# A transformer layer: the last 512 queries of a core attended in two blocks of 256

## The chip, the cores and the metric

The kernel runs on 8 cores of one Trainium2 chip. Each core has four of the 32 sequences and works alone; nothing passes between cores. The time is that of the slowest core, in microseconds (us) of the device. A core has a TensorE for matmuls (PE), a VectorE (DVE), a ScalarE (ACT), a GpSimd (POOL) and a SyncE (SP), whose queue issues most DMAs; each works through its own instructions in order and waits for the others by semaphores.

## The reference, cut to what matters

```
x = encodings                                # [32, 2048, 1024], float32
y = layernorm(x)
qkv = y @ attn_w.T + attn_b                  # 16 heads of 64
scores = k . q / 8                           # per head, k index i, q index j
scores = where(i <= j, scores, -10000)       # causal
probs = softmax(scores over k)
x = x + (probs . v) @ out_w.T + out_b
z = layernorm(x)
s = z @ Win + bin_                           # 64 features
h = relu(s[..., None] * W1 + b1)             # 16 inner values a feature
g = einsum('btmh,mh->btm', h, W2) + b2
x = x + g @ Wout + bout
```

## The kernel before, in words

A core treats its 8192 tokens in 16 stages of 512 (`i` = 0 to 15; `QB` = 512). Stage `i` belongs to sequence `i // 4`, and its queries see the keys of all stages of that sequence up to it, so stage 15, the last, has 16 key tiles of 128, of which the last four hold the diagonal.

Attention of a stage goes head by head in rounds (`rounds_of`, line 37), each of four key tiles: two slots of 1024 PSUM columns, a slot being two tiles by 512 queries. A round's scores (step S, line 569) are matmuls of 64 rows; the even and the odd key tile use different halves of the array and run side by side. ACT takes the exponential of a slot (line 766) into `s_probs`; on the round with the diagonal, GpSimd multiplies each slot by a triangle (line 840). Step A (line 592) multiplies the probabilities by `s_v`, 65 columns a product (64 and the sum), 16 products a full round and 10 in the diagonal one, all into one bank `psO`. After the last round of a head VectorE takes a reciprocal and multiplies (lines 687 and 691); the next head's first product waits for that. Each pair of heads is transposed by DMA into `s_ct` (step CT, line 505).

Beside attention stands the work of chains, 8 matmuls of 512 columns into one bank `psF`: QK and V (the projections of this and the next stage), OP (output projection, for row `t` of 128 tokens and half `r`), SC (the input product of the FFN, 128 features) and FC (the feature product, which sums the relus by a 0/w2 matrix `s_fmat` to 64 features); WO (output of the FFN) is one matmul a token row and half. The epilogue of stage `i` (OP, layer norm, T2 transposes, SC, 8 relus RE on ACT at line 780, FC, WO, store) runs beside attention of stage `i + 1`. GpSimd adds the output bias to each residual row half (XB, line 848), VectorE adds chain results (line 729), takes statistics (LS, line 702) and normalizes (LN, line 716), ACT makes the standard deviation (LR, lines 773 and 775). LXR loads a residual row (line 485), and the row's buffer is the one from which the stage before stores its output.

The order of all steps is written by a planner, `plan` (line 180), that every engine then follows in its own queue. It puts, for each round m, the scores of round m + 1, then some parts of chains (2 matmuls each), then the products of round m. It takes as many parts as a pace says: the stage's TensorE work spread evenly over its ScalarE work, with constants for the length of each. `tokens` (line 48) lists a stage's chains in order and hangs the small steps of the other engines (LS, LN, XB and so on) behind chains. In the last of each four stages three score slots are in use and chains have one bank; elsewhere two slots and three banks. After the last stage's attention the epilogue of stage 15 stands alone, with SC, RE and FC in two passes of 256 tokens.

## Time and profile before

| | |
|---|---|
| median of 3 runs | 1867.79 us (1863.86, 1867.79, 1983.38) |
| profiled execution | 1862.89 us; span of its slowest core 1861.2 us |
| spans of the 8 cores | 1851.9 to 1861.2 us |
| granted TensorE clock, mean | 0.971 to 0.976 |
| PE busy | 1649.8 us, 89% |
| ACT busy | 1289.6 us, 69% |
| DVE busy | 790.3 us, 42% |
| POOL busy | 492.6 us, 26% |
| busy tenths of PE in the last 8 of 40 slices | 9 9 9 9 8 9 6 5 |
| PE clock in the last 4 slices, tenths | 9 9 7 6 |
| chain that ended last | PE 62%, ACT 12%, DVE 8%, DMA 5% |

The span runs from the first to the last instruction of the core; the profiled execution's own time has 1.7 us more around it. A slice is 46.5 us long. The whole epilogue of the last stage lies in the last one and a bit.

### The profile page before, as it was taken

What the parts mean: (1) busy time and instruction counts of PE and PEld (TensorE: products, weight loads), DVE (VectorE), ACT (ScalarE), POOL (GpSimd) and SP (SyncE); (2) the same over time, 40 slices, a digit from 0 to 9 for tenths busy, and PEclk for the clock granted to TensorE, in tenths of its full rate; (3) what the DMA queues carried; (4) which work ended last, traced back from release to release, by engine and by line L of the source; (5) the groups of instructions that cost most, each with busy time, mean ns of one, the idle gap of its engine ahead of it and who ended that gap; (6) DMA issues with size and microseconds to landing.
All of it is one profiled execution on the core that took longest, in us unless ns stands there. A gap on an engine that the chain in (4) does not pass through costs nothing.

```text
span 1861.2 us, 39955 instructions; the slowest of 8 cores (1851.9 to 1861.2 us)
## 1 busy us (share of the span) xinstructions
PE 1649.8 (89%) x15511; PEld 825.8 (44%) x15778; DVE 790.3 (42%) x1640; ACT 1289.6 (69%) x1738; POOL 492.6 (26%) x665
## 2 busy tenths in 40 slices
PE   3779999999899999999899999999999999998965
PEld 1334445444444445444444444445444444444522
DVE  3423435443374434444364524454255533531324
ACT  0235787888836687878845688878965678778951
POOL 0222323131142413113142423213124322313101
PEclk9989999999999999999999999999999999999976
DMA  7784455252265635244163727244246544522123
GB/s 149 129 149 107 100 128 119 65 142 50 66 168 121 140 104 124 42 134 101 44 152 91 187 59 164 62 123 97 38 123 124 158 94 128 95 65 72 23 71 107
DMA packets 332299, 196.18 MB, mean 105 GB/s; under 512 B 289039, under 2 KB 305423, under 8 KB 332112
## 3 DMA queue, kind: packets, MB, share of 16 engines
q1 hardware_dynamic: 326656, 184.64, 41.8%
q0 software_dynamic: 4656, 8.92, 3.2%
q8 instruction: 126, 2.06, 0.5%
q14 instruction: 61, 0.50, 0.1%
q10 hardware_dynamic: 800, 0.05, 0.0%
HBM read 85.00 MB, written 33.55 MB: 64 GB/s over the span
## 4 chain that ended last, share of the span: by engine, by line
PE 62%; ACT 12%; DVE 8%; issue 7%; DMA 5%; SPq 3%; POOL 2%; DVEq 0%; ACTq 0%; POOLq 0%
PE psS L537 20%; PE psF L537 17%; PE psS L569 12%; PE psO L592 11%; ACT s_probs L766 8%; ACT s_ct L780 4%; DVE s_xln L716 3%; SPq L517 2%; DMA s_xr<-x 2%; DVE s_st L702 1%; DMA s_xl<-x 1%; DMA s_xlnT<-s_xln 1%; POOL s_probs L840 1%; POOL s_xr L848 1%; DVE s_combn L691 1%
## 5 line engine op out<-in xcount | busy, mean ns | idle before, releaser
L766 ACT ACTIVATE s_probs<-psS 128x1024 bf16<-128x1024 f32 (+2 forms) x1280 | 1063.4, 901 | 421.1 <-PE psS L569 417.6
L840 POOL TENSOR_TENSOR s_probs<-s_probs,s_tril 128x256 bf16<-128x256 bf16 x512 | 335.6, 676 | 1266.5 <-ACT s_probs L766 1266.1
L592 PEld LDWEIGHTS psO<-s_v,s_probs 128*128 128x128 bf16 x8704 | 349.3, 98 | 199.1 <-issue 56.3
L592 PE MATMUL psO<-s_v,s_probs 128*128 128x65 bf16 x8704 | 376.1, 194 | 32.6 <-DVE s_combn L691 22.6
L569 PE MATMUL psS<-s_q,s_k 64*128 64x512 bf16 (+3 forms) x1280 | 357.5, 352 | 16.0 <-ACT s_probs L766 8.7
L569 PE MATMUL psS<-s_qx,s_k 64*128 64x512 bf16 (+3 forms) x1280 | 357.7, 352 | 13.8 <-ACT s_probs L766 13.0
L537 PE MATMUL psF<-s_xlnT,s_wqk 128*128 128x512 bf16 x910 | 241.1, 387 | 35.9 <-DMA s_xlnT<-s_xln 26.0
L537 PE MATMUL psS<-s_xlnT,s_wqk 128*128 128x512 bf16 x1010 | 257.9, 383 | 8.9 <-issue 5.1
L687 DVE RECIPROCAL s_rc<-psO 128x4 f32<-128x4 f32 x256 | 44.9, 175 | 329.6 <-PE psO L592 328.4
L537 PEld LDWEIGHTS psS<-s_xlnT,s_wqk 128*128 128x128 bf16 x1064 | 95.0, 98 | 142.8 <-issue 46.4
L537 PEld LDWEIGHTS psF<-s_xlnT,s_wqk 128*128 128x128 bf16 x984 | 85.7, 99 | 160.9 <-issue 71.8
L848 POOL TENSOR_TENSOR s_xr<-s_xr,s_ob 128x512 f32<-128x512 f32 x128 | 147.1, 1171 | 27.9 <-DMA s_xr<-x 27.8
L537 PE MATMUL psS<-s_ow,s_ct 128*128 128x512 bf16 x532 | 133.7, 387 | 7.0 <-DVE s_xr L729 3.5
L537 PE MATMUL psS<-s_wv,s_xlnT 128*128 128x512 bf16 x500 | 126.2, 385 | 13.8 <-DMA s_wv<-wv_r 8.9
L537 PE MATMUL psF<-s_wv,s_xlnT 128*128 128x512 bf16 x460 | 122.1, 387 | 14.5 <-DMA s_xlnT<-s_xln 10.0
L729 DVE TENSOR_TENSOR s_xr<-psF,s_xr 128x512 f32<-128x512 f32 x126 | 86.5, 687 | 87.5 <-PE psF L537 61.7
L729 DVE TENSOR_TENSOR s_xr<-psS,s_xr 128x512 f32<-128x512 f32 x130 | 88.3, 682 | 79.0 <-PE psS L537 34.1
L537 PE MATMUL psF<-s_ow,s_ct 128*128 128x512 bf16 x425 | 111.8, 381 | 5.5 <-issue 5.2
L780 ACT ACTIVATE s_ct<-s_xln,s_b,s_w 128x512 bf16<-128x512 f32 (+1 forms) x136 | 99.5, 794 | 23.0 <-DVE s_xln L736 22.9
L691 DVE TENSOR_TENSOR s_combn<-psO,s_rc 128x256 bf16<-128x256 f32 x256 | 108.7, 424 | 9.3 <-DVE s_rc L687 0.5
L569 PEld LDWEIGHTS psS<-s_q,s_k 64*128 64x128 bf16 x1280 | 80.4, 94 | 47.9 <-ACT s_probs L766 19.4
L569 PEld LDWEIGHTS psS<-s_qx,s_k 64*128 64x128 bf16 x1280 | 80.4, 94 | 43.6 <-ACT s_probs L766 24.5
(67 smaller groups left out, 1007.7 us busy)
## 6 DMA issues: line engine op xcount, KB each, us to landing
s_xr<-x SPq DMA_DIRECT2D x66, 512.0 KB, 5.5
out<-s_xr SPq DMA_DIRECT2D x64, 512.0 KB, 3.1
s_xl<-x SPq DMA_DIRECT2D x62, 512.0 KB, 4.7
s_qx<-s_q SPq DMA_DIRECT2D x256, 64.0 KB, 2.0
s_k<-s_kst SPq DMA_DIRECT2D x512, 32.0 KB, 1.9
s_wqk<-wqk_p POOLq DMA_DIRECT2D x8, 512.0 KB, 7.6
s_wv<-wv_r POOLq DMA_DIRECT2D x4, 512.0 KB, 7.7
s_ct<-s_combn SPq DMA_TRANSPOSE x128, 2.6
```

The source lines that it names most:

```text
L517: e.dma_start(dst[64 * par:64 * par + 64, :, hd, :], src[64 * hd:64 * hd + 64, :, par, :]).then_inc(k_in[u], 16)
L537: mm = e.matmul(psF[f][0:rows, 0:mv.shape[-1]], lhs(c), mv, start=c == 0, stop=c == 7, skip_group_check=True)
L569: mm = e.matmul(psS[:, o:o + nq], s_k[lo:lo + 64, ko:ko + 128], q[lo:lo + 64, u * QB + q0:u * QB + q0 + nq], start=True, stop=True, skip_g ...
L592: mm = e.matmul(psO[:, t * 65:(t + 1) * 65], P[:, o:o + 128], s_v[:, (kt * NH + h) * 65:(kt * NH + h + 1) * 65], start=first and j == 0 an ...
L687: w.on(e.reciprocal(rc, ov[:, :, 64:65]), attended, a + 1).then_inc(recipd, 1)
L691: w.on(e.tensor_tensor(dst, ov[:, :, 0:64], rc.broadcast_to([128, 4, 64]), ALU.mult), recipd, head + 1).then_inc(normed, 1)
L716: norm = e.tensor_scalar(s_xln[a][b % 2][:, h * 512:(h + 1) * 512], src[:, h * 512:(h + 1) * 512], s_mv[a][:, b * 2:b * 2 + 1], s_rs[a][:, ...
L729: w.on(e.tensor_tensor(xr, psF[bank[key]], xr, ALU.add), *filled(key)).then_inc(free[bank[key]], 1)
L766: w.on(e.activation(s_probs[(a % 2) * 2 + j][:, c0:c1], psS[:, o + c0:o + c1], AF.Exp, bias=0.0, scale=0.125), scored, 2 * a + j + 1).then ...
L780: e.activation(s_ct[i % 2][:, a * QB + tk.start:a * QB + tk.stop], s_s[i][:, tk], AF.Relu, bias=s_b1[:, a:a + 1], scale=s_w1[:, a:a + 1]). ...
L840: w.on(e.tensor_tensor(dg, dg, tri, ALU.mult), expd, 2 * a + j + 1).then_inc(masked, 1)
L848: e.tensor_tensor(s_xr[a][:, c], s_xr[a][:, c], s_ob[:, c], ALU.add).then_inc(biased, 1)
```

## The change

Stage 15's 512 queries are attended in two blocks of 256 (`blocks`), all 16 heads of the first, then all 16 of the second. A slot of 1024 columns now holds four key tiles by 256 queries, that is four score matmuls of 256 columns, so a head has two rounds in each block. Only one slot in two rounds needs a mask. The first block sees 14 key tiles, the second 16. For stage 15 the number of slots, of exponentials and of products of 65 columns is what it was.

The steps beside these rounds are now listed by hand in `last_tokens`, for three parts: block one has V and QK of stage 15 and most of OP of stage 14; block two has the rest of stage 14's epilogue and OP of stage 15 for rows 0 and 1; after it come SC, FC, WO of rows 0 and 1 and the whole epilogue of rows 2 and 3. `LAGS` makes the planner hold back SC, FC and WO until some time after what they use. The residual rows 0 and 1 of stage 15 go to the buffers `s_xl`, which are free by then, so they are loaded early.

In all stages FC loads 128 columns of `s_fmat` instead of 64 (the next chunk's columns fill the upper half, whose results nobody reads), and each of its 8 matmuls waits for its own relu instead of for all of them.

```diff
+def blocks(nst):
+
+    return [(i, 0, 4) for i in range(nst - 1)] + [(nst - 1, 0, 2), (nst - 1, 2, 2)]
+
+
+def slots_of(i, t0, nt):
+
+    past = 4 * (i % NG) + t0
+    out = []
+    if nt == 4:
+        for k in range(0, past, 2):
+            out.append(Slot(((0, k, 0, 0, 512), (1, k + 1, 512, 0, 512)), 0, 1024, None))
+        out.append(Slot(((0, past, 0, 0, 512), (1, past + 1, 512, 128, 384)), 0, 896, (0, 512, 0)))
+        out.append(Slot(((0, past + 2, 256, 256, 256), (1, past + 3, 512, 384, 128)), 256, 640, (256, 256, 0)))
+        return out
+    q = t0 * 128
+    for k in range(0, past - past % 4, 4):
+        out.append(Slot(tuple((n % 2, k + n, 512 * (n % 2) + 256 * (n // 2), q, 256) for n in range(4)),
+                        0, 1024, None))
+    diag = ((0, past, 256, q, 256), (1, past + 1, 768 if past % 4 else 512, q + 128, 128))
+    if past % 4:
+        out.append(Slot(((0, past - 2, 0, q, 256), (1, past - 1, 512, q, 256)) + diag, 0, 896, (0, 512, 256)))
+    else:
+        out.append(Slot(diag, 256, 640, (256, 256, 0)))
+    return out
+
+
+def rounds_of(blk, nst):
+    i, t0, nt = blocks(nst)[blk]
+    slots = slots_of(i, t0, nt)
+    return [Round(blk, i, t0, nt, h, n == 0, n + 2 == len(slots), slots[n:n + 2])
+            for h in range(NH) for n in range(0, len(slots), 2)]
+
+
+LATE = 7
+LAGS = (("SC", "OP", 7.5), ("FC", "SC", 12.0), ("WO", "FC", 1.0))
...
+def last_tokens(part, nst):
...
+    if part == 0:
+        for t in range(4):
+            chain("V", st, t, 1, [("LXR", epi, t, 0)] + [("XB", epi, t, h) for h in range(2)])
+        for u in range(LATE, 8):
+            for k in range(2):
+                chain("QK", st, u, k)
+        C[-1][5].extend([("LXR", st, 0, 0), ("LXR", st, 1, 0)])
+        sides = ([], [("LS", epi, 1, 0), ("XB", st, 0, 0)],
+                 [("XB", st, 0, 1)], [("LS", epi, 1, 1), ("LR", epi, 1, 0)],
+                 ln(epi, 0), ln(epi, 1) + [("LS", epi, 1, 2), ("XB", st, 1, 0), ("XB", st, 1, 1)])
+        for n, side in enumerate(sides):
+            chain("OP", epi, n // 2, n % 2, side)
+        return C, H
+    if part == 1:
+        relu = [("RE", epi, j, 0) for j in range(8)]
+        chain("OP", epi, 3, 0)
+        chain("OP", epi, 3, 1, [("LS", epi, 1, 3), ("LR", epi, 1, 1)])
+        chain("OP", st, 0, 0, ln(epi, 2))
+        chain("OP", st, 0, 1, ln(epi, 3) + [("LS", st, 1, 0)])
+        chain("OP", st, 1, 0)
+        chain("SC", epi, 0, 0, relu[0:2])
+        chain("OP", st, 1, 1, [("LS", st, 1, 1), ("LR", st, 1, 0)] + relu[2:6])
+        chain("FC", epi, 0, 0, ln(st, 0) + relu[6:8])
+        C[-2][5].extend(relu[6:8])
+        del C[-1][5][2:]
+        for n in range(8):
+            t, r = divmod(n, 2)
+            H.append(("WO", epi, t, r, 8, (ln(st, 1) if n == 0 else [("LXR", st, t, 0)] if r and t >= 2 else [])))
+        chain("SC", st, 0, 0, [("XB", st, t, h) for t in (2, 3) for h in range(2)] +
+              [("RE", st, j, 0) for j in range(8)])
+        chain("FC", st, 0)
+        for t in range(2):
+            for r in range(2):
+                H.append(("WO", st, t, r, 10, []))
+        return C, H
+    chain("OP", st, 2, 0)
+    chain("OP", st, 2, 1, [("LS", st, 1, 2)])
+    chain("OP", st, 3, 0)
+    chain("OP", st, 3, 1, [("LS", st, 1, 3), ("LR", st, 1, 1)] + ln(st, 2) + ln(st, 3))
+    chain("SC", st, 1, 0, [("RE", st, j, 1) for j in range(8)])
+    chain("FC", st, 1)
+    for t in (2, 3):
+        for r in range(2):
+            H.append(("WO", st, t, r, 6, []))
+    return C, H
 
...
 
 def round_us(r):
 
-    even = EVEN[r[0] % NG]
-    if r[4]:
+    even = EVEN[r.i % NG]
+    if r.nt < 4:
+        streams = sum(max(p[4] for p in s.pieces[k:k + 2]) for s in r.slots for k in range(0, len(s.pieces), 2))
+        products = sum(r.t0 + r.nt - p[3] // 128 for s in r.slots for p in s.pieces)
+        return 0.19 + streams / 2400, products * 0.029, sum(0.08 + 0.000836 * (s.c1 - s.c0) for s in r.slots)
+    if r.last:
         return 0.576, 10 * 0.029, 1.20 + even * 0.642
     return 0.688, 16 * 0.029, 1.842
...
+        begun = clock
...
+        def take_short(forced=False):
+            nonlocal nh, spent, clock
+            if nh < len(H) and H[nh][4] <= nc_ and (forced or ready(H[nh])):
...
+        def ready(tok):
+            for kind, after, lag in LAGS if i >= nst - 1 else ():
+                if tok[0] == kind and clock < ended_at.get((after, tok[1]), -99.0) + lag:
+                    return False
+            return True
+
...
+            if not forced and not at and not ready(C[nc_]):
+                return False
+            clock += PART * MM_US
+            if at + PART == 8:
+                ended_at[C[nc_][0], C[nc_][1]] = clock
...
+            clock = max(clock + work[m], begun + acted - exps[m])
...
-        s_fmat = sb("s_fmat", [128, 8 * 64], BF16)
+        s_fmat = sb("s_fmat", [128, 9 * 64], BF16)
```

```diff
-                    w.wait_ge(relud, relus(i, a))
+                    def features(c):
+                        w.wait_ge(relud, relus(i, a) - 7 + c)
+                        return s_fmat[:, c * 64:c * 64 + 128]
...
+        def row(i, t):
+            return s_xl[t] if i == nst - 1 and t < 2 else s_xr[t]
...
-                    w.wait_ge(ct_in[k], 64 * (i + 1))
+                    w.wait_ge(ct_in[k], 64 * (i + 1 + (i == nst - 1 and a >= 2)))
```

How instructions move, first on GpSimd. These are all of its rows from the last stage on, before; L840 is a mask, L848 a bias add:

```order
L840 TENSOR_TENSOR s_probs<-s_probs,s_tril 128x2x128 x22
L848 TENSOR_TENSOR s_xr<-s_xr,s_ob 128x512 x8
L840 TENSOR_TENSOR s_probs<-s_probs,s_tril 128x2x128 x30
L848 TENSOR_TENSOR s_xr<-s_xr,s_ob 128x512 x8
```

and now, where L975 is the mask and L984 the bias add:

```order
L975 TENSOR_TENSOR s_probs<-s_probs,s_tril 128x2x128 x22
L984 TENSOR_TENSOR s_xr<-s_xr,s_ob 128x512 x2
L975 TENSOR_TENSOR s_probs<-s_probs,s_tril 128x2x128
L984 TENSOR_TENSOR s_xr<-s_xr,s_ob 128x512 x2
L975 TENSOR_TENSOR s_probs<-s_probs,s_tril 128x2x128
L984 TENSOR_TENSOR s_xr<-s_xr,s_ob 128x512 x2
L975 TENSOR_TENSOR s_probs<-s_probs,s_tril 128x2x128 x2
L984 TENSOR_TENSOR s_xr<-s_xr,s_ob 128x512 x2
L975 TENSOR_TENSOR s_probs<-s_probs,s_tril 128x2x128 x5
L984 TENSOR_TENSOR s_xl<-s_xl,s_ob 128x512
L975 TENSOR_TENSOR s_probs<-s_probs,s_tril 128x2x128
L984 TENSOR_TENSOR s_xl<-s_xl,s_ob 128x512
```

The eight adds of stage 14's rows stood in one piece behind the first masks of the stage; now they stand in pairs with masks between, and the first adds of stage 15 follow in block one.

Second, TensorE (PE) at the end of attention, before. L592 is a value product, L630 WO, L537 a chain matmul:

```order
L592 MATMUL psO<-s_v,s_probs 128x65 x10
L630 MATMUL psF<-s_wout,s_g 128x512 x4
L537 MATMUL psS<-s_ow,s_ct 128x512 x16
L537 MATMUL psF<-s_ow,s_ct 128x512 x8
L537 MATMUL psS<-s_ow,s_ct 128x512 x16
L537 MATMUL psF<-s_ow,s_ct 128x512 x8
L537 MATMUL psS<-s_ow,s_ct 128x512 x16
L537 MATMUL psF<-s_ct,s_win 128x256 x8
L537 MATMUL psS<-s_ct,s_fmat 64x256 x8
L630 MATMUL psS<-s_wout,s_g 128x512
L630 MATMUL psF<-s_wout,s_g 128x512
L630 MATMUL psS<-s_wout,s_g 128x512 x2
```

and now, where L724 is a value product, L764 WO and L670 a chain matmul:

```order
L724 MATMUL psO<-s_v,s_probs 128x65 x15
L670 MATMUL psF<-s_ct,s_win 128x256 x8
L670 MATMUL psS<-s_ct,s_fmat 128x256 x8
L764 MATMUL psS<-s_wout,s_g 128x512
L764 MATMUL psF<-s_wout,s_g 128x512
L764 MATMUL psS<-s_wout,s_g 128x512 x2
L670 MATMUL psF<-s_ow,s_ct 128x512 x8
L670 MATMUL psS<-s_ow,s_ct 128x512 x16
L670 MATMUL psF<-s_ow,s_ct 128x512 x8
L670 MATMUL psS<-s_ct,s_win 128x256 x8
L670 MATMUL psS<-s_ct,s_fmat 128x256 x8
```

Behind the last products stood four WO and eight OP chains; now SC, FC and WO of the first 256 tokens come first, then four OP chains, then SC and FC of the others.

Third, TensorE in block one, one head (L701 a score matmul, L670 a chain of the output projection, L724 the products):

```order
L670 MATMUL psF<-s_ow,s_ct 128x512 x4
L724 MATMUL psO<-s_v,s_probs 128x65 x16
L701 MATMUL psS<-s_q,s_k 128x256
L701 MATMUL psS<-s_qx,s_k 128x256
L701 MATMUL psS<-s_q,s_k 128x256
L701 MATMUL psS<-s_qx,s_k 128x256
L701 MATMUL psS<-s_q,s_k 128x256
L701 MATMUL psS<-s_qx,s_k 128x256
L701 MATMUL psS<-s_q,s_k 128x256
L701 MATMUL psS<-s_qx,s_k 128x256
L670 MATMUL psF<-s_ow,s_ct 128x512 x4
L724 MATMUL psO<-s_v,s_probs 128x65 x11
```

A round has four pairs of 256 columns, or a shorter one with the diagonal, and 16 or 11 products.

## Rows read from the trace of the kernel before

**Rows 1.** Busy time by window: us, busy of each engine (instructions), clock, DMA.
```profile
1710.00:1769.00 59.00, 54.83 (x710) 30.02 (x720) 17.84 (x40) 58.90 (x73) 11.65 (x18) 1.00 0.16 25
```

**Rows 2.** Waits from 1686 to 1807: engine, who for whom, us, times, longest.
```profile
ACT s_probs L766 <- PE psS L569: 16.0, 7, 6.7
...
PE psF L537 <- DMA s_ct<-s_xln: 8.1, 1, 8.1
...
PE psF L537 <- ACT s_ct L780: 5.9, 1, 5.9
...
ACT s_rs L773 <- DVE s_mv L705: 1.5, 1, 1.5
```

**Rows 3.** Timeline (start, us, engine, instruction, idle before): GpSimd, TensorE, ScalarE, early last stage.
```profile
1682.08 8.94 POOL L848 TENSOR_TENSOR s_xr<-s_xr,s_ob 128x512 f32<-128x512 f32 x8 [2.29 <-DMA s_xr<-x]
...
1691.69 0.97 PE L592 MATMUL psO<-s_v,s_probs 128*128 128x65 bf16 x10 [5.60 <-POOL s_probs L840]
...
1696.58 60.57 ACT L766 ACTIVATE s_probs<-psS 128x1024 bf16<-128x1024 f32 x72 [1.39 <-PE psS L569]
```

**Rows 4.** Groups by shape, 1686 to 1807: busy, mean ns, idle before; exponentials.
```profile
L766 ACT ACTIVATE s_probs<-psS 128x1024 bf16<-128x1024 f32 x84 | 80.3, 1065 | 15.2 <-PE psS L569 15.2
...
L766 ACT ACTIVATE s_probs<-psS 128x896 bf16<-128x896 f32 x14 | 13.4, 960 | 0.8 <-PE psS L569 0.8
...
L766 ACT ACTIVATE s_probs<-psS 128x384 bf16<-128x384 f32 x14 | 7.6, 544 | 0.0
```

**Rows 5.** Timeline of TensorE, two rounds of the last stage.
```profile
1737.65 0.39 PE L569 MATMUL psS<-s_q,s_k 64*128 64x512 bf16 x1
...
1738.14 0.60 PE L537 MATMUL psF<-s_ow,s_ct 128*128 128x512 bf16 x2
...
1748.06 0.39 PE L569 MATMUL psS<-s_q,s_k 64*128 64x512 bf16 x1
...
1748.29 0.38 PE L569 MATMUL psS<-s_q,s_k 64*128 64x512 bf16 x1
...
1748.60 0.60 PE L537 MATMUL psF<-s_ow,s_ct 128*128 128x512 bf16 x2
1749.04 0.64 PE L592 MATMUL psO<-s_v,s_probs 128*128 128x65 bf16 x16
1749.62 0.39 PE L569 MATMUL psS<-s_q,s_k 64*128 64x512 bf16 x1
```

**Rows 6.** Groups by line, whole span: weight loads of products and feature product.
```profile
L592 PEld LDWEIGHTS psO<-s_v,s_probs 128*128 128x128 bf16 x8704 | 349.3, 98 | 199.1 <-issue 56.3 <-POOL s_probs L840 15.9 <-ACT s_probs L766 0.6
...
L537 PEld LDWEIGHTS psS<-s_ct,s_fmat 128*64 128x64 bf16 x104 | 10.6, 118 | 30.7 <-issue 24.5
```

**Rows 7.** Timeline of all engines, from the last value product on.
```profile
1805.47 0.35 PE L592 MATMUL psO<-s_v,s_probs 128*128 128x65 bf16 x3 [0.23 <-POOL s_probs L840]
...
1810.97 5.60 PE L537 MATMUL psS<-s_ow,s_ct 128*128 128x512 bf16 x15 [0.22 <-issue]
...
1831.69 0.69 DVE L729 TENSOR_TENSOR s_xr<-psS,s_xr 128x512 f32<-128x512 f32 x1 [0.62 <-PE psS L537]
...
1835.85 2.66 SPq L498 DMA_TRANSPOSE s_ct<-s_xln  x2
...
1845.78 1.89 PE L537 MATMUL psF<-s_ct,s_win 128*128 128x256 bf16 x8
...
1848.28 4.04 ACT L780 ACTIVATE s_ct<-s_xln,s_b,s_w 128x256 bf16<-128x256 f32 x8 [7.17 <-DVE s_xln L736]
...
1852.46 1.89 PE L537 MATMUL psS<-s_ct,s_fmat 128*64 128x256 bf16 x8 [4.80 <-ACT s_ct L780]
...
1856.85 1.28 DVE L729 TENSOR_TENSOR s_xr<-psS,s_xr 128x512 f32<-128x512 f32 x2
```

**Rows 8.** The transposed tile's view, 1765 to 1862: transposes from issue to landing.
```profile
DMA to landing us min/median/max: 2.4/3.1/3.3
```

**Rows 9.** The page's DMA issues: KB each, us to landing.
```profile
s_xr<-x SPq DMA_DIRECT2D x66, 512.0 KB, 5.5
```

204 lines of the change are left out of this document (113 added, 91 removed).

## The prediction

> **What bounds the kernel now.** I read the busy table of the page first: PE is busy for 89% of the span, ACT for 69%, and the slices show PE at 9 almost throughout, but falling to 8, 9, 6, 5 at the end, with the granted clock down to 0.7 and 0.6. So the body is TensorE's, and the end is nobody's. The change touches the body in one small thing only (the feature product); the rest of it lies in the last stage (its attention runs from about 1671 us) and in what follows. There I went by busy time per window, then by waits, then by the timeline of one engine at a time.
>
> In the undisturbed middle of the last stage ACT is busy for 58.9 of 59 us [rows 1]. Nine heads, 72 exponentials, take 60.6 us there [rows 3], so 6.73 us a head. PE keeps up: a round of four score matmuls, two chain matmuls and 16 value products is 1.56 us from one score matmul to the next [rows 5]. **The last stage is bound by ScalarE wherever nothing stalls it.** What stalls it is seen in the waits: ACT waits 16.0 us for scores and 1.5 us for a variance [rows 2], 17.5 us in all. Three places make them. GpSimd adds the bias to all four rows of tokens in one piece, 8.9 us, with the masks queued behind it, so PE stands 5.6 us for a mask and ACT behind it [rows 3]. PE waits 8.1 us at the input product SC for a transposed row, and 5.9 us at the feature product FC for the relus [rows 2]; both stand in PE's queue ahead of the next scores.
>
> Then the end: the last value product begins at 1805.47 and is done 0.35 later, at 1805.8 [rows 7]. From there to 1861.2 nothing but the epilogue of 512 tokens is left: 55.4 us. Its links: 15 of the 64 output-projection matmuls at the half clock in 5.60 us, layer norm, transposes, then two passes of SC, 8 relus, FC and WO one behind the other [rows 7].
>
> **The change, part by part.**
>
> *Exponentials.* A head was six slots of 1024 columns, one of 896, one of 384. It is now three of 1024 and one of 384 in the first block, three of 1024 and one of 896 in the second: the same eight instructions. From the lengths 1065, 960 and 544 ns [rows 4] I take the differences (0.105 and 0.521), which with 6.73 a head give 0.92 us for a full slot, 0.815 and 0.40. So ACT needs 3.16 us a head in block one, 3.57 in block two. Cost: nothing.
>
> *TensorE in block one.* A round's scores take 0.54 us up to the chain matmul, the round with the diagonal 0.49; 16 products take 0.58, so 11 take 0.40; a chain matmul is 0.22 [rows 5]. That is 2.01 us a head. The order gives block one 48 parts of two chain matmuls, 6 matmuls a head, 1.32 us. Each slot of 1024 is now two pairs of 256 columns instead of one of 512: the same columns streamed, but one more pair, 3 a head here (112 in the stage). What a pair more costs isn't in the trace. Below: nothing, since the two loads of a pair start together and 16 loads of 98 ns mean [rows 6] are issued within 0.58 us. Above: one whole load, 0.098. I take 0.02, the gap between two pairs (0.23 from pair to pair [rows 5] less 0.21 of stream), because the products are the nearest row; that is 0.06. Sum 3.39 against ACT's 3.16: **PE becomes the bound of block one by 0.23 us a head, 3.7 us.** In block two PE has 2.2 for attention and four chain matmuls and half a WO a head, about 3.2 against 3.57: ACT stays ahead.
>
> The Trainium skill ("TensorE: Matmul & The Clock Gate", section "LDWEIGHTS (loading the stationary operand)") speaks against the change here: a load takes as long as its columns need at 1.2 GHz whatever the rows, 107 ns for 128 columns, which is as much as 256 columns stream. By that price the 112 pairs would add up to 12 us and the sum below would end near 1848. The trace's 98 ns mean [rows 6] agrees with its size and shows no cost in the products, so I keep 0.02.
>
> *The stalls.* The bias adds of stage 14 now come two at a time with masks between (1.1 us each by [rows 3], so 2.2 us in gaps of 2.5 between two masks of 0.65). One pair comes right behind its load, which lands 5.5 us after issue [rows 9], so I keep 1 us of loss. SC and FC come some four rounds behind what they wait for; a transpose lands 3.1 us after issue [rows 8], four rounds are over 6 us: both PE waits go. The relus themselves, ACT work, stay. ACT takes the variance of rows 0 and 1 of the last stage early (0.5 us) and now has three places where it can wait for one, where it had one wait of 1.5: I put 1.5 more. A burst of six relus leaves PE idle and so at a lower clock for some rounds, 1 us. The stage's sum: 17.5 - 3.7 - 1 - 2 - 1 = **9.8 us gained**; ends 3 and 17.
>
> *Twice as many head ends.* Each has a reciprocal and a multiply on VectorE, and the next head's first product waits for them; PE has a round's scores (0.54) and chain matmuls (0.44) to do meanwhile. I cost it at nothing; if a layer-norm piece stands ahead on VectorE, up to 0.7 us, which in block two ACT's lead covers.
>
> *The end.* T is the end of the last product. PE goes into SC of the first 256 tokens at once, at the full clock: half of the 1.89 of [rows 7], T+1.1. Relus start 0.6 later (1845.78+1.89 to 1848.28) and take 4.0: T+5.8. FC now waits relu by relu, so only its last matmul is left, 0.5 instead of 1.9+0.1: T+6.3. The output rows: from FC's end (1854.35) to the last add's end (1858.13) is 3.8 us, and the bank of the first OP chain is free 1.3 before: T+8.8. The last column transpose is held behind the load of row 3, which waits for a store, but lands well before that. 32 OP matmuls: 15 in 5.60, 17 at 0.22: T+18.1. From the last add (1831.69) to the first transpose 4.2, to the second 1.3, landing 3.1 [rows 7, 8]: T+26.7. SC and the step to the relus 2.5, relus 4.0, FC's rest 0.5, to the last add 3.8, and store to the end (1858.13 to 1861.2) 3.1: T+40.6. Against 55.4: **14.8 us gained.** Ends: 17.6 (full clock in SC and OP) and 11 (half clock for all 32 matmuls, 3.6 more).
>
> *Feature product over 128 columns.* 136 loads of 118 ns become like the 98 ns ones [rows 6], 20 ns each, 2.7 us if all of it counts, nothing if hidden. I take 1. The Trainium skill ("Weight-path perf modes — Fast Weight Load (FWL) and DoubleRow", same page) has fast loads only at 128 columns; the two rows agree in direction, and by its factor of two the gain would still be under 136 x 0.06 = 8 us, an estimate that the 98 ns row doesn't bear out.
>
> **Sum.** 9.8 + 14.8 + 1 = 25.6 us off the profiled execution's 1862.9: 1837.3. That execution lies below all three runs shown (1863.9, 1867.8, and a disturbed 1983.4); against the median it is 4.9 low, against the lower one 1. I put the changed kernel's median 2 us above its sum: **1839**.
>
> **Rivals.**
> (a) *Block one gives the stage's gain back.* The extra pairs cost a load each (48 x 0.08 = 3.8 us more in block one), the bias adds delay masks twice (3 us), and the head ends wait for VectorE (2 us). Against it: products overlap their loads. For it: PE's margin in block one is negative already. Stage gain about 1, time 1848. The load-time rule of the skill above would lead here.
> (b) *Everything goes.* No PE bound in block one, all waits gone, full clock at the end: 17 + 17.6 + 2.7 = 37 us, 1826 on the profile's basis, 1828 as a median. For it: the planner balances the two engines; against: 0.23 us a head.
> (c) *Slower than before.* One psO bank serves all heads, and each head and block now ends with the chain: last exponential, mask (0.65), products, reciprocal, multiply, next head's product, and only then the scores two rounds on. It closes twice as often, 32 times over half as many rounds. If ACT, which can run one round ahead, idles over 25.6/32 = 0.8 us at each, the gain is gone; with 1.2 us, one VectorE piece and a late mask together, it is 38 us and 1877. Against it: the same chain closes 16 times today without a visible ACT wait in [rows 1], with about 0.3 us to spare, as ACT has 1.3 to 1.8 us of work in hand.
> (d) *The change doesn't do what it says.* The order shows the chains where the words put them, so this keeps no chance of its own.
>
> **How the numbers follow.** Forecast (1831 to 1845) 0.65; (a) 0.18; (b) 0.12; (c) 0.05. The range of 8 in 10 runs from 1829, near (b), to 1851, past (a). Two per cent, about what a measurement of this kernel can tell from no change, is 37 us: only (b) reaches below 1830.4, only the worse part of (c) above 1905. Faster 0.12, within 0.86, slower 0.02.
>
> **What would show it.** Right: ACT busy over 95% from 1690 to the last exponential; no PE wait over 2 us at SC or FC; the last product near 1796; about 41 us from there to the end; in block one a pitch of 3.4 us a head with ACT idle about 0.2. Wrong: a pitch over 3.6 in block one (the pair cost), PE waits for GpSimd's masks above 1 us behind a bias add, PE waiting for the multiply at head ends, or a clock of 0.5 through the last 32 OP matmuls. A last stage that starts other than before would mean that the feature product did more than I gave it.

## The result, and the profile of the changed kernel

The changed kernel takes 1843.4 us (median of 4 runs, 1842.4 to 1847.9), against 1865.8 for the kernel before on the same chip: a ratio of 0.9889, 95% interval 0.9865 to 0.9914, so 1.1% faster. (Some executions of every kernel are disturbed and take longer; ratios here and below leave them out, medians don't, and where the two disagree, as for tail_op_first, the ratio counts.) The profiled execution took 1842.4, with spans of 1823.8 to 1840.9 us on the eight cores. The forecast was 1839, in a range of 1829 to 1851. The time is in the range; the way to it is not the one that was forecast, and most of what follows is about that.

The page of the profile after, its busy times and slices (busy time of an engine, busy tenths, granted clock in tenths):

```profile
PE 1685.3 (92%) x16002; PEld 836.3 (45%) x16002; DVE 794.9 (43%) x1673; ACT 1291.1 (70%) x1738; POOL 493.5 (27%) x665
PE   3789999999899999999999999999999999999875
PEclk9899999999999999999999999999999999999986
```

PE's last slices now read 8, 7, 5, where they read 8, 9, 6, 5. To see where the time came from, I cut every core's trace at three instants and took medians over the eight cores: the reciprocal on VectorE that ends the last head of stage 14, the last reciprocal of all, which follows the last product at once, and the end. Such a triple stands with each run below as its marks, in the order of the table's columns.

| us, medians of 8 cores | up to stage 14's last head | last stage | from its last reciprocal to the end | span |
|---|---|---|---|---|
| before | 1666.3 | 134.0 | 55.3 | 1854.9 |
| after | 1662.0 | 133.1 | 39.6 | 1836.5 |
| gained | 4.3 | 0.9 | 15.7 | 18.4 |
| forecast | 1 | 9.8 | 14.8 | 25.6 |

Each column has its own medians, so they don't add up: the three gains make 20.9 us against 18.4 for the span. The profiled executions differ by 20.5 us (1862.9 and 1842.4).

The end came close to the forecast. The last stage gained almost nothing, and the stages ahead of it gained more than they were given. Core 0 of after, its slowest, busy time by window (block one, block two, the end):

```profile
core 0: us, PE busy (x) PEld busy (x) DVE busy (x) ACT busy (x) POOL busy (x), PEclk, DMA share, GB/s
1666.00:1729.00 63.00, 56.34 (x756) 32.95 (x754) 20.32 (x54) 53.55 (x68) 24.05 (x28) 0.97 0.29 79
1729.00:1799.00 70.00, 56.26 (x807) 34.11 (x808) 26.74 (x67) 60.89 (x72) 10.95 (x16) 0.93 0.18 51
1799.00:1840.90 41.90, 22.18 (x76) 7.91 (x72) 14.70 (x28) 8.57 (x18) 4.52 (x4) 0.64 0.31 102
```

ScalarE is busy for 85% of block one and 87% of block two, where over 95% was forecast. What it waits for is in the waits of the last stage (core 0, 1670 to 1800 us; engine, line, what it waited for: total us, times, longest):

```profile
engine line waited for: us in total, times, longest us
ACT s_probs L901 <- PE psS L701: 13.1, 13, 2.7
PE psS L701 <- ACT s_probs L901: 7.0, 5, 4.4
PE psO L724 <- DVE s_combn L827: 6.8, 8, 2.4
PE psO L724 <- POOL s_probs L975: 5.8, 6, 2.8
ACT s_rs L908 <- DVE s_mv L841: 2.9, 3, 1.5
```

The waits at SC and FC of [rows 2] are gone, as forecast. In their place stand three others: the multiply that ends a head (8 times), masks (6 times), and scores that wait for ScalarE, of which one is 4.4 us long. The timeline shows the worst of each. **The mask** (start us, duration, engine, line, operation, count, idle before and its releaser):

```profile
1674.61 2.26 POOL L984 TENSOR_TENSOR s_xr<-s_xr,s_ob 128x512 f32<-128x512 f32 x2 [3.38 <-DMA s_xr<-x]
1676.83 0.67 POOL L975 TENSOR_TENSOR s_probs<-s_probs,s_tril 128x256 bf16<-128x256 bf16 x1
1677.55 0.35 PE L724 MATMUL psO<-s_v,s_probs 128*128 128x65 bf16 x3 [2.75 <-POOL s_probs L975]
1678.48 1.41 ACT L901 ACTIVATE s_probs<-psS 128x1024 bf16<-128x1024 f32 x2 [2.70 <-PE psS L701]
```

GpSimd stood 3.38 us for the residual row, because the bias adds come right behind the load; the mask was queued behind both adds, PE behind the mask and ScalarE behind PE. The old chain of 8.94 us [rows 3] is shorter, not gone. **A head's end:**

```profile
1727.05 1.24 DVE L852 TENSOR_SCALAR s_xln<-s_xr,s_mv,s_rs 128x512 bf16<-128x512 f32 x2
1728.21 1.27 DVE L838 BATCH_NORM_STATS2 s_st<-s_xr 128x6 f32<-128x512 f32 x2
1729.52 0.21 DVE L841 BATCH_NORM_AGGREGATE s_mv<-s_st 128x2 f32<-128x12 f32 x1
1729.65 0.12 DVE L823 RECIPROCAL s_rc<-psO 128x2 f32<-128x2 f32 x1
1729.80 0.29 DVE L827 TENSOR_TENSOR s_combn<-psO,s_rc 128x128 bf16<-128x128 f32 x1
1730.23 0.65 PE L724 MATMUL psO<-s_v,s_probs 128*128 128x65 bf16 x16 [2.41 <-DVE s_combn L827]
1731.25 1.94 ACT L901 ACTIVATE s_probs<-psS 128x1024 bf16<-128x1024 f32 x2 [2.30 <-PE psS L701]
```

The reciprocal and multiply take 0.4 us and stand behind 2.7 us of layer norm. **The relus:**

```profile
1770.41 4.32 ACT L915 ACTIVATE s_ct<-s_xln,s_b,s_w 128x512 bf16<-128x512 f32 x6
1775.69 0.39 PE L701 MATMUL psS<-s_qx,s_k 64*128 64x256 bf16 x1 [4.40 <-ACT s_probs L901]
```

PE comes back at the half clock (granted clock in the column before the last two):

```profile
1681.00:1773.10 92.10, 80.94 (x1148) 48.14 (x1145) 33.90 (x89) 82.29 (x102) 23.22 (x30) 1.00 0.16 42
1773.10:1783.40 10.30, 7.33 (x58) 3.81 (x59) 0.46 (x2) 8.92 (x11) 1.33 (x2) 0.50 0.00 0
```

The clock falls to 0.50 (1.2 GHz) inside the idle stretch, which runs from 1771.3 to 1775.7, and is back at 1.00 (2.4 GHz) at 1783.4. The 0.97 of block one is a single stretch too, 3.4 us at 0.50 from 1677.6 on, around the late mask. Between the two the clock is 1.00 for 92 us, through waits of up to 2.4 us.

Where nothing stalls, block one ran at 3.15 to 3.40 us a head, one head at 3.89 (3.39 forecast), and in it two pairs of 256 columns start 0.11 us apart, with no visible step for the load. The end of the same core, to set beside [rows 7]:

```profile
1798.72 0.39 PE L724 MATMUL psO<-s_v,s_probs 128*128 128x65 bf16 x7 [1.04 <-POOL s_probs L975]
1798.95 1.03 PE L670 MATMUL psF<-s_ct,s_win 128*128 128x256 bf16 x8
1800.60 4.04 ACT L915 ACTIVATE s_ct<-s_xln,s_b,s_w 128x256 bf16<-128x256 f32 x8 [2.68 <-DVE s_xln L872]
1804.86 1.17 SPq L637 DMA_TRANSPOSE s_ct<-s_combn  x1
1808.36 3.57 PE L670 MATMUL psF<-s_ow,s_ct 128*128 128x512 bf16 x8 [0.50 <-DMA s_ct<-s_combn]
1818.28 0.69 DVE L865 TENSOR_TENSOR s_xr<-psF,s_xr 128x512 f32<-128x512 f32 x1 [0.76 <-PE psF L670]
1826.74 1.86 PE L670 MATMUL psS<-s_ct,s_win 128*128 128x256 bf16 x8 [8.49 <-DMA s_ct<-s_xln]
1829.22 4.04 ACT L915 ACTIVATE s_ct<-s_xln,s_b,s_w 128x256 bf16<-128x256 f32 x8 [8.13 <-DVE s_xln L872]
1836.86 0.68 DVE L865 TENSOR_TENSOR s_xr<-psF,s_xr 128x512 f32<-128x512 f32 x1
```

With T = 1799.1, the end of the last product: SC at T+0.9, relus at T+5.5, FC at T+6.1 (a relu takes 0.5, and the last matmul alone is left behind it), the start of OP for rows 2 and 3 at T+9.3, the start of its last add at T+19.2, the transposes landed by T+27.6, the last add done at T+38.4, the end at T+41.8. The forecast had T+1.1, 5.8, 6.3, 8.8, 18.1, 26.7, 37.5 and 40.6. No instant is off by over 1.2 us.

### The profile page after: what moved, and what is told of

The parts are those of the page before. It is cut to its first block, busy times and chain, and to the rows that moved or that the text cites. A ratio compares the mean times of both kernels' runs of the same rounds, so it can differ in the third digit from the quotient of the medians.

```text
span 1840.9 us, 40861 instructions; the slowest of 8 cores (1823.8 to 1840.9 us)
## 1 busy us (share of the span) xinstructions
PE 1685.3 (92%) x16002; PEld 836.3 (45%) x16002; DVE 794.9 (43%) x1673; ACT 1291.1 (70%) x1738; POOL 493.5 (27%) x665
## 3 DMA queue, kind: packets, MB, share of 16 engines
q1 hardware_dynamic: 326912, 184.64, 40.4%
## 4 chain that ended last, share of the span: by engine, by line
PE 65%; ACT 10%; DVE 8%; issue 5%; DMA 5%; SPq 5%; POOL 1%; DVEq 0%; ACTq 0%; POOLq 0%
PE psS L670 21%; PE psF L670 19%; PE psS L701 13%; PE psO L724 11%; ACT s_probs L901 7%; DVE s_xln L852 3%; ACT s_ct L915 3%; SPq L650 2%; DVE s_st L838 2%; DMA s_xl<-x 1%; DVE s_combn L827 1%; DMA s_xr<-x 1%; DMA s_wv<-wv_r 1%; DVE s_xr L865 1%; DMA s_xlnT<-s_xln 1%
## 5 line engine op out<-in xcount | busy, mean ns | idle before, releaser
L975 POOL TENSOR_TENSOR s_probs<-s_probs,s_tril 128x256 bf16<-128x256 bf16 x512 | 336.1, 676 | 1260.2 <-ACT s_probs L901 1259.9
L724 PEld LDWEIGHTS psO<-s_v,s_probs 128*128 128x128 bf16 x8704 | 351.4, 98 | 197.6 <-issue 57.9
L724 PE MATMUL psO<-s_v,s_probs 128*128 128x65 bf16 x8704 | 375.7, 194 | 35.2 <-DVE s_combn L827 28.0
L701 PE MATMUL psS<-s_qx,s_k 64*128 64x512 bf16 (+2 forms) x1392 | 357.8, 338 | 19.0 <-ACT s_probs L901 18.6
L701 PE MATMUL psS<-s_q,s_k 64*128 64x512 bf16 (+2 forms) x1392 | 357.7, 337 | 16.9 <-ACT s_probs L901 10.2
L670 PE MATMUL psF<-s_xlnT,s_wqk 128*128 128x512 bf16 x984 | 255.4, 388 | 23.7 <-DMA s_xlnT<-s_xln 23.5
L670 PE MATMUL psS<-s_xlnT,s_wqk 128*128 128x512 bf16 x1064 | 267.8, 383 | 2.4 <-DMA s_wqk<-wqk_p 2.4
L823 DVE RECIPROCAL s_rc<-psO 128x4 f32<-128x4 f32 (+1 forms) x272 | 47.1, 173 | 335.7 <-PE psO L724 334.7
L670 PEld LDWEIGHTS psS<-s_xlnT,s_wqk 128*128 128x128 bf16 x1064 | 95.0, 98 | 141.8 <-issue 44.7
L670 PEld LDWEIGHTS psF<-s_xlnT,s_wqk 128*128 128x128 bf16 x984 | 86.1, 99 | 159.8 <-issue 70.6
L984 POOL TENSOR_TENSOR s_xr<-s_xr,s_ob 128x512 f32<-128x512 f32 x124 | 143.0, 1172 | 21.7 <-DMA s_xr<-x 21.6
L670 PE MATMUL psS<-s_wv,s_xlnT 128*128 128x512 bf16 x536 | 134.0, 387 | 6.9 <-DMA s_wv<-wv_r 6.9
L670 PE MATMUL psF<-s_wv,s_xlnT 128*128 128x512 bf16 x488 | 129.0, 391 | 8.8 <-DMA s_xlnT<-s_xln 7.7
L670 PE MATMUL psF<-s_ow,s_ct 128*128 128x512 bf16 x496 | 129.2, 385 | 0.6 <-DMA s_ct<-s_combn 0.5
L670 PE MATMUL psS<-s_ow,s_ct 128*128 128x512 bf16 x528 | 129.6, 384 | 0.0
L827 DVE TENSOR_TENSOR s_combn<-psO,s_rc 128x256 bf16<-128x256 f32 (+1 forms) x272 | 111.2, 409 | 9.4
L701 PEld LDWEIGHTS psS<-s_qx,s_k 64*128 64x128 bf16 x1392 | 89.3, 94 | 49.5 <-ACT s_probs L901 29.9
L701 PEld LDWEIGHTS psS<-s_q,s_k 64*128 64x128 bf16 x1392 | 89.3, 94 | 47.6 <-ACT s_probs L901 19.4
```

Source lines behind the costliest of these rows:

```text
L670: mm = e.matmul(psF[f][0:rows, 0:mv.shape[-1]], lhs(c), mv, start=c == 0, stop=c == 7, skip_group_check=True)
L701: mm = e.matmul(psS[:, o:o + nq], s_k[lo:lo + 64, ko:ko + 128], q[lo:lo + 64, u * QB + q0:u * QB + q0 + nq], start=True, stop=True, skip_g ...
L724: mm = e.matmul(psO[:, k * 65:(k + 1) * 65], P[:, o:o + 128], s_v[:, (kt * NH + r.h) * 65:(kt * NH + r.h + 1) * 65], start=opening, stop=r ...
L823: w.on(e.reciprocal(rc, ov[:, :, 64:65]), attended, a + 1).then_inc(recipd, 1)
L827: w.on(e.tensor_tensor(dst, ov[:, :, 0:64], rc.broadcast_to([128, nt, 64]), ALU.mult), recipd, head + 1).then_inc(normed, 1)
L975: w.on(e.tensor_tensor(dg, dg, tri, ALU.mult), expd, 2 * a + j + 1).then_inc(masked, 1)
```

## The experiments

Each ratio is to the kernel before, run on the same chip beside it, whose median was 1863.9 to 1866.0 us. The first four take the change apart.

**fc_only**: the kernel before with the change's feature product alone.

```diff
-    w.wait_ge(relud, relus(i, a))
-    chain(s, f, lambda c: s_fmat[:, c * 64:(c + 1) * 64], ..., rows=64)
+    def features(c):
+        w.wait_ge(relud, relus(i, a) - 7 + c)
+        return s_fmat[:, c * 64:c * 64 + 128]
+    chain(s, f, features, ...)
```

> The kernel before with the feature product alone changed: 128 columns of weights and a wait for each relu; the attention of the last stage undivided. Marks used, as medians over the cores: the reciprocal of the last head of stage 14 (before 1666.3 us, changed kernel 1662.0), from there to the last reciprocal (134.0 and 133.1), from there to the end (55.3 and 39.6). Theory 1: the 4.3 us by which the changed kernel reaches the last stage earlier come from the feature product. Then mark one is near 1662, the last stage stays at 134 less about 1, the end loses about 3 (two passes of 1.5), and the time is 1865.8 - 4 - 1 - 3, about 1858. Rival: they come from the scatter of the first stages' weight loads (1.4 us of them stand already at the end of stage 0) and from the planner's slightly shifted chain parts; then mark one is within 1.5 us of 1666 and the time is about 1862.

Measured: 1859.4 us, ratio 0.9957 (0.9933 to 0.9981), so 8 us gained, give or take 4.5. Marks: 1663.5, 132.9, 52.0.

**cols_only**: of that, the 128 columns without the waits relu by relu.

```diff
-    chain(s, f, lambda c: s_fmat[:, c * 64:(c + 1) * 64], ..., rows=64)
+    chain(s, f, lambda c: s_fmat[:, c * 64:c * 64 + 128], ...)
```

> The kernel before with 128 columns of feature weights and the one wait for all relus as it was. Theory 1 (the wider weight load is what speeds the stages): mark one as in the run with both, near 1662, the end unchanged at 55, time about 1861. Rival (the relu by relu wait does it, since a feature product no longer stands in TensorE's queue for the last relu): mark one stays near 1666, time about 1865. In both the end keeps 55.3 but for 0.3.

Measured: 1863.5 us, ratio 0.9998 (0.9986 to 1.0009). Marks: 1666.7, 133.6, 55.4, the same as before. The groups of the feature product and its loads, whole span, core 0, of cols_only (line, engine, operation, shapes, count | busy us, mean ns | idle before, releaser):

```profile
L537 PE MATMUL psS<-s_ct,s_fmat 128*128 128x512 bf16 x88 | 22.2, 380 | 4.2 <-ACT s_ct L781 4.2
L537 PE MATMUL psF<-s_ct,s_fmat 128*128 128x512 bf16 x32 | 9.5, 412 | 5.9 <-ACT s_ct L781 5.9
L537 PEld LDWEIGHTS psS<-s_ct,s_fmat 128*128 128x128 bf16 x104 | 9.2, 103 | 31.3 <-issue 24.2
```

And of fc_only:

```profile
L537 PE MATMUL psS<-s_ct,s_fmat 128*128 128x512 bf16 x88 | 22.2, 381 | 0.0
L537 PE MATMUL psF<-s_ct,s_fmat 128*128 128x512 bf16 x32 | 9.6, 409 | 1.3 <-ACT s_ct L783 1.3
L537 PEld LDWEIGHTS psS<-s_ct,s_fmat 128*128 128x128 bf16 x104 | 9.3, 99 | 22.7 <-issue 14.7
```

In both, a load of 128 columns takes about 100 ns, where one of 64 took 118 [rows 6]. That buys nothing. What the feature product gained is PE's idle time ahead of it: 4.2 and 5.9 us in cols_only, 0.0 and 1.3 in fc_only. The 5.9 us are one wait in the last stage, the one of [rows 2]; ahead of that stage stand the 4.2 us (waits of PE in cols_only, core 0, up to 1664 us):

```profile
PE psS L537 <- ACT s_ct L781: 4.2, 7, 0.9
```

The Trainium skill ("TensorE: Matmul & The Clock Gate", section "Weight-path perf modes — Fast Weight Load (FWL) and DoubleRow") has the fast load only for a full 128 columns; the direction is confirmed by these rows, while its measured factor of two shows neither in the mean nor, by cols_only, in the time.

**blocks_only**: the change without its feature product (64 columns, and FC waits for all eight relus).

```diff
-    def features(c): ...
-    chain(s, f, features, ...)
+    w.wait_ge(relud, relus(i, a))
+    chain(s, f, lambda c: s_fmat[:, c * 64:(c + 1) * 64], ..., rows=64)
```

> The changed kernel with the feature product as before: 64 columns, one wait for all relus. Theory 1: the blocks bring the end's gain less 3 us (two passes of 1.5), nothing ahead of the last stage: mark one near 1666, last stage 133 to 134, end near 42.5, time about 1850. Rival (the blocks or their planner help ahead of the last stage): mark one near 1662, time about 1846.

Measured: 1851.9 us, ratio 0.9921 (0.9896 to 0.9945). Marks: 1668.1, 132.7, 42.8. The two halves add up: 0.9957 x 0.9921 is 0.9878, and 0.9889 was measured. Part of the forecast's end (3.2 us of it, 42.8 against 39.6) is the feature product's. The first mark bears on it too: the three kernels without the waits relu by relu have it at 1666.3, 1666.7 and 1668.1 us, the nine whose stages 0 to 14 are the changed kernel's or fc_only's at 1660.5 to 1664.8. That spread of 4.3 us is also what a single first mark is worth.

**one_block_moved**: fc_only, one block as before, but with the stalls of the last stage taken out by moving steps, and the stage's chains taken 10% faster to make room for that.

```diff
+    if i == nst - 1: pace *= 1.1
...
+    if i == nst - 1 and nc_ and not at and n < len(flat) - 1:
+        gap = {"SC": 4, "FC": 5}.get(C[nc_][0], 0)
+        if n < done_at + gap:
+            return False
...
-    after(max(lead - 1, 0) + 2 * t + h if has_n else 0, ("XB", epi, t, h))
+    after(max(lead - 1, 0) + 2 * t + h if has_n else (t if i < nst else 0), ("XB", epi, t, h))
```

> No blocks: the last stage's 512 queries attended as before, with the new feature product, and only the causes of the three stalls moved: the bias adds of stage 14 in pairs behind four different chains, SC four rounds behind the last output projection chain, FC five rounds behind SC, the chains of the stage taken 10% faster to make room. It tells how much of the last stage's stalls was to be had without blocks. Theory 1 (the blocks of 256 bring new stalls that ate 15 us, so one block without the old ones is short): last stage about 134 - 14 = 120 us, and the end shorter by the four WO matmuls and the late residual rows that stood ahead of the output projection (about 6) and by 3 for the feature product, 46; time about 1840, as fast as the changed kernel. Rival (what holds the last stage at 133 is ScalarE or VectorE work that is there with one block too): last stage 128 or more, time about 1850.

Measured: 1843.0 us, ratio 0.9882 (0.9852 to 0.9912). Marks: 1660.7, 125.2, 48.2. So the stalls of [rows 2] were worth 7.7 us (132.9 less 125.2), as one block; the end is 3.8 us shorter than fc_only's besides, and the first mark 2.8 lower, within its scatter. A kernel without any blocks is as fast as the changed one. **If the changed kernel's last stage is slow by what was put beside its rounds, and not by their shape, then moving those steps must shorten it with the rounds as they are.** The next runs try that, one cause at a time, each on the changed kernel.

**dve_after_last**: in the last stage VectorE's layer-norm steps (statistics, normalizing) go behind the reciprocal and multiply where a head's last products come next.

```diff
+    for pos, s in enumerate(steps):
+        if s.kind in ("LS", "LN") and ahead[pos]:   # next A ends a head
+            held.append(s); continue
+        order.append(s)
+        if s.kind == "A":
+            order.extend(held); held = []
```

> The changed kernel, with one thing moved on VectorE alone, in the last stage: statistics and normalizing pieces that stood in its queue ahead of a head's reciprocal now stand behind that head's multiply. Theory 1 (the new stall is VectorE in front of the head ends, closed twice as often: TensorE waited 6.8 us for the multiply in the last stage of the changed kernel): TensorE's wait for the multiply falls under 2 us, the last stage goes from 133.1 to about 128, time 1838.5. Rival (ScalarE or the masks set the pace and the waits only move to them, or the variance on ScalarE is late instead, since it waits for the statistics): the last stage stays at 132 or more.

Measured: 1842.0 us, ratio 0.9896 (0.9839 to 0.9953). Marks: 1661.1, 129.3, 41.3. The time alone can't tell it from the changed kernel; the marks can: the last stage is 3.8 us shorter on the median core, block one 59.6 us instead of 62.9, and the pitch of block one's heads 11 and 12 falls from 4.6 and 3.4 to 3.1 and 3.8, that of heads 15 and 16 from 5.8 and 6.0 to 4.9 and 3.9. PE's waits for the multiply in the stage go from 6.8 us to 0.3 (core 0). The end gives 1.7 us back: the last column transpose is issued 4.9 to 8.2 us behind the last reciprocal, by core, instead of 4.0 to 5.7.

**adds_later**: the bias adds of a row of stage 14 hang one chain behind their load instead of right behind it.

```diff
-    chain("V", st, t, 1, [("LXR", epi, t, 0)] + [("XB", epi, t, h) for h in range(2)])
+    chain("V", st, t, 1, [("LXR", epi, t, 0)] + ([("XB", epi, t - 1, h) for h in range(2)] if t else []))
```

> The changed kernel, with the bias adds of each of stage 14's four rows hung one projection chain later, so that their residual row has landed when GpSimd comes to them; the loads stay where they were. Theory 1 (a mask stood behind an add that waited 3.4 us for its row; TensorE stood 2.75 us and ScalarE 2.7 and 1.7): heads 3 and 4 of block one fall from 4.7 and 4.6 us to 3.4 each, block one from 62.9 to about 60.3, time 1841. Rival (the adds alone, 2.3 us in a gap of 2.5, delay the masks wherever they stand): block one stays over 62.

Measured: 1840.5 us, ratio 0.9871 (0.9842 to 0.9900). Marks: 1663.2, 130.5, 40.6; block one 60.9. Heads 3 and 4, where the mask was late, go from 4.7 and 4.6 us to 3.1 and 3.8.

**relus_spread**: the burst of six relus of stage 14 goes one relu a round.

```diff
-    chain("OP", st, 1, 1, [...] + relu[2:6])
-    chain("FC", epi, 0, 0, ln(st, 0) + relu[6:8])
+    chain("OP", st, 1, 1, [...])
+    chain("FC", epi, 0, 0, ln(st, 0))
...
+    while j < 8:
+        at += 1
+        if out[at].kind == "A":
+            out.insert(at + 1, Step("RE", nst - 2, j, 0, 0, 8)); j += 1
```

> The changed kernel, with the relus of stage 14 two behind SC and then one after each round, instead of two and a burst of six. ScalarE's work is the same. Theory 1 (the burst leaves TensorE idle 4.4 us, drops its clock to half, and scores and FC at the half clock then make ScalarE wait 3 us): heads 27 and 28, 8.1 and 7.6 us, lose some 3 us together, FC of eight matmuls takes 1.9 us instead of 3.2, block two goes from 70.2 to about 67, time 1840. Rival (ScalarE is the bound there and has merely the same work in another order): block two stays within 1 us of 70.

Measured: 1845.5 us, ratio 0.9878 (0.9842 to 0.9915). Marks: 1660.5, 132.0, 40.4. Block two is 1.2 us shorter (69.5 to 68.3 on the median core), block one 1.3 longer, which this edit doesn't touch; with 1.1 us for the whole stage, where the cores of the changed kernel alone lie between 131.0 and 137.1, this is the least certain of the three, and that the burst cost anything is not shown by it. Nor did the half clock go: on core 0 PE's longest wait for ScalarE in the stage is now 1.5 us, and the clock is at 0.50 all the same from 1768.7 to 1778.9, as long as before. So that idle stretch alone does not explain the half clock.

**tail_op_first**: behind the last product, OP of row 2 comes ahead of FC of the first 256 tokens, and the load of row 3 moves so that it doesn't hold back the last column transpose.

```diff
-    H.append(("WO", epi, t, r, 8, (... [("LXR", st, t, 0)] if r and t >= 2 else [])))
-    chain("SC", st, 0, 0, [("XB", st, t, h) ...] + [("RE", st, j, 0) ...])
-    chain("FC", st, 0)
+    H.append(("WO", epi, t, r, 8, (... [("LXR", st, t, 0)] if r and t == 2 else [])))
+    chain("SC", st, 0, 0, [("LXR", st, 3, 0)] + [("XB", st, t, h) ...] + [("RE", st, j, 0) ...])
...
     chain("OP", st, 2, 1, [("LS", st, 1, 2)])
+    chain("FC", st, 0)
```

> The changed kernel, its end in another order: behind SC of the first 256 tokens come the first two output projection chains of the others, then FC, then the other two chains, and WO of the first 256 tokens only behind them; the load of the last residual row is issued behind the last column transpose instead of ahead of it. Theory 1 (while ScalarE makes the eight relus TensorE has nothing to do, and the second half's path waits behind the first half's): the last projection chain ends some 4 us earlier, the end goes from 39.6 to about 36, time 1839.5. Rival (the path of the second half then starts at the landing of the last transpose, with the clock at half for longer): the end stays over 38.5.

Measured: 1845.7 us, ratio 0.9863 (0.9829 to 0.9897). Marks: 1664.8, 132.9, 37.3: the end is 2.3 us shorter. The links that the forecast had sized right could still be reordered.

**all_mended**: the four edits above together; moreover at most two parts (four matmuls) a round in the last stage, and FC may follow SC after 10 us instead of 12.

```diff
+    parts += 1
-    stop = SLOTS[r.i % NG] == 3 and not at
+    stop = SLOTS[r.i % NG] == 3 and not at or i >= nst - 1 and parts == 2
...
-LAGS = (("SC", "OP", 7.5), ("FC", "SC", 12.0), ("WO", "FC", 1.0))
+LAGS = (("SC", "OP", 7.5), ("FC", "SC", 10.0), ("WO", "FC", 1.0))
```

> The changed kernel with every mended cause at once: in the last stage VectorE's layer-norm pieces behind the multiply that ends a head; the bias adds of stage 14 one chain later than their load; the six relus one a round, and SC and FC at most two parts (four matmuls) a round; behind the last product OP of row 2 ahead of FC of the first 256 tokens. Theory that the last stage's loss is a handful of stalls, each with its own cause: their single gains add up, 3.8 + 2.6 + 1.1 = 7.5 us, so the last stage takes 125.6 us instead of 133.1, the rest behind the last reciprocal 37.3 instead of 39.6, the span (median of cores) 1825 to 1827, time 1829 to 1832. Rival, that they share one slack (ScalarE's lead is used up by whichever stall comes next, so taking one away lengthens another): last stage 129 at best, time 1835 to 1838.

Measured: 1832.5 us, ratio 0.9817 (0.9803 to 0.9831): the fastest kernel of this study, 1.8% under the one before. Marks: 1663.5, 123.8, 38.5. The last stage lost 9.3 us where the single runs gave 7.5, so the causes don't share one slack; where the other 1.8 us come from is open, as no run tried the cap on parts or the shorter lag alone. The last stage's waits in it (core 0, 1670 to 1793 us):

```profile
PE psS L709 <- ACT s_probs L925: 7.6, 7, 2.2
ACT s_probs L925 <- PE psS L709: 4.1, 10, 1.9
PE psO L732 <- POOL s_probs L999: 3.7, 7, 1.0
PE psO L732 <- DVE s_combn L851: 0.3, 1, 0.3
```

The wait for the multiply went from 6.8 us to 0.3, the longest wait for a mask from 2.8 to 1.0, and ScalarE's wait for scores from 13.1 to 4.1. Its busy share and the clock (1669 to 1792 us is the last stage):

```profile
1669.00:1792.00 123.00, 109.66 (x1563) 66.10 (x1564) 48.72 (x124) 114.63 (x140) 35.18 (x44) 0.99 0.27 70
```

ScalarE is busy for 93%, and the granted clock is 0.99 where it was 0.97 and 0.93: 3.4 us at the half clock are left of 13.7. On other cores up to 6.8 us are. The end, though, is only 1.1 us shorter than the changed kernel's 39.6 and not 2.3:

```profile
1799.62 5.17 PE L678 MATMUL psS<-s_ow,s_ct 128*128 128x512 bf16 x16 [6.38 <-DMA s_ct<-s_combn]
```

PE stands 6.4 us for the last column transpose. It was issued at 1793.93, 1.0 us behind the end of the last multiply, and PE goes on only 5.7 us after its issue, where the changed kernel's took 3.5 (1804.86 to 1808.36). The transpose itself took 5.6 us from issue to landing, against 3.4. The store of stage 14's last row and the load of row 2 were issued 0.4 and 0.9 us ahead of it on the same queue, and the store landed 0.4 us ahead of it. On cores 3 and 7, where that load had gone out 1.0 us ahead of the last reciprocal and not 0.6 behind it, the transpose took 4.2 and 3.9 us. That these two transfers hold it up is thus likely, but no run moved them.

**one_block_mended**: one_block_moved with the same mendings, but for the new order of the end, which needs the blocks.

```diff
+    out[:] = [s for s in out if not (s.kind == "RE" and s.i == nst - 2)]   # put back one a round
...
-    gap = {"SC": 4, "FC": 5}.get(C[nc_][0], 0)
+    gap = {"SC": 4, "FC": 9}.get(C[nc_][0], 0)
...
+    stop = SLOTS[i % NG] == 3 and not at or i == nst - 1 and parts == 2
```

> The kernel before (one block of 512, so with no early end) with the 128-column, relu-by-relu feature product and the same mendings in its last stage: bias adds apart, SC and FC held back, at most two parts a round, relus one a round, layer-norm pieces behind the multiply at a head's end. It had 125.2 us in the last stage with a 4.5 us and a 5.1 us gap on TensorE left. Theory that those two were a VectorE piece and the relu burst: 118 to 121 us, then 48 to 52 us to the end, time 1833 to 1839, so the two blocks with the same mendings are ahead by only 4 to 8 us: what they gain behind the last product less what their pitch of 3.4 us a head in block one costs. Rival, that the gaps move elsewhere: 125 us, 1843, and the two blocks are ahead by 12.

Measured: 1838.7 us, ratio 0.9859 (0.9845 to 0.9873). Marks: 1662.0, 122.0, 48.7. With equal mendings, on the same chip, the two blocks are ahead by 6.2 us (the intervals of the ratios don't touch): 10.2 gained at the end, 1.8 given back in the stage, 1.5 in the first mark, which is within its scatter. That is what the blocks, with the order of the end that they allow, are worth here. It also answers the question that one_block_moved left: the shape of the rounds costs the last stage 1.8 us, and what stood beside them cost the changed kernel's 9.3.

**extra_pairs**: the changed kernel, and in stages 1 to 14 every slot of two matmuls of 512 columns is written as four of 256, in two pairs.

```diff
+    pieces = r.slots[j].pieces
+    if pieces[-1][4] == 512:
+        pieces = [(g, kt, col + o, q0 + o, 256) for o in (0, 256) for g, kt, col, q0, _ in pieces]
```

> The changed kernel with every full slot of 1024 columns in stages 1 to 14 written as four score matmuls of 256 columns instead of two of 512, the order of all steps unchanged: 42 such slots a head, 672 more pairs of score matmuls, all where TensorE is the bound. It prices the term that the forecast took at 0.02 us a pair. My theory: 0.01 to 0.02 each, so 7 to 13 us in all, 1850 to 1857; if they are free, 1843. Rival, that each pair costs the load of its two stationary tiles, 0.098 us: 66 us, 1909. A pair more is then worth 112 x that in the last stage of the change: 1 to 2 us, or 11.

Measured: 1847.6 us, ratio 0.9899 (0.9878 to 0.9919), against 0.9889 for the changed kernel. The difference is 1.9 us for 672 pairs, 0.003 us each; the two intervals together allow 6 us more, so at most about 0.012. The stages in question end 1.7 us later (1663.7), which is within the scatter of that mark. On core 4, in stage 13, pairs of the new form follow each other as closely as in block one:

```profile
1500.05 0.28 PE L704 MATMUL psS<-s_qx,s_k 64*128 64x256 bf16 x1
1500.17 0.27 PE L704 MATMUL psS<-s_qx,s_k 64*128 64x256 bf16 x1
```

The Trainium skill ("TensorE: Matmul & The Clock Gate", section "LDWEIGHTS (loading the stationary operand)") prices a load by its columns whatever its rows; as an estimate from that page, 672 loads of 107 ns would be 72 us if they stood in the path. The length of a load is confirmed by the profile (the loads of these pairs take 94 ns). That it stands in the path, which was this estimate's own assumption, is refuted by the run: it lies beside the matmul ahead.

**mended_dve_everywhere**: all_mended, with VectorE's layer-norm steps held behind the multiply in all stages (but for those that open stage 0; with these held too, on the changed kernel as dve_after_all, the order deadlocks, so that there is no time for it).

```diff
-    nxt_last = r.last and r.i == nst - 1
+    nxt_last = r.last
```

> The kernel with all four mendings (1832.5 us), and VectorE's layer-norm pieces behind the multiply at the end of a head in all stages, not in the last alone. Theory: in stages 0 to 14 TensorE is busy nearly throughout and has chain parts to put beside a head's end, so nothing there hangs on the multiply: 1830 to 1835. Rival: it costs there too, 0.05 us for each of 240 heads, so 1819 to 1823, with the reciprocal that ends stage 14's last head some 10 us earlier than at 1663.5.

Measured: 1845.1 us, ratio 0.9893 (0.9876 to 0.9910): 14 us *slower* than all_mended, outside both expectations. Marks: 1674.6, 124.6, 39.1. PE's waits in the body (core 0, 600 to 1660 us) of all_mended, then of this kernel:

```profile
PE psF L772 <- DVE s_xr L889: 7.0, 6, 2.0
PE psO L732 <- DVE s_combn L851: 12.9, 22, 1.7
```

```profile
PE psF L772 <- DVE s_xr L889: 10.2, 7, 2.0
PE psF L678 <- DMA s_xlnT<-s_xln: 8.6, 2, 4.6
PE psO L732 <- DVE s_combn L851: 1.0, 5, 0.3
```

The reorder did what it says, 12.9 us to 1.0. It made the normalized rows late, and PE now waits 8.6 us for their transposes and 3.2 more for VectorE's adds. Stage 0's last head ends 7.6 us later too (163.8 against 156.2; in all other runs it ends at 152.9 to 156.8). The waits shown account for nothing net in this window (11.9 less, 11.8 more); the first mark's 11.1 us are 7.6 from stage 0 and 3.5 from later stages. Which of the late pieces does it in stage 0 was not tried alone.

## Why the prediction was right or wrong

**The end: right, link by link.** 14.8 us forecast, 15.7 measured on medians of the cores; on the basis of the forecast, from the last product to the end of the slowest core, it is 13.6 (55.4 less 41.8). OP and the transposes were 1 us later than forecast because the last column transpose was issued 5.2 us after the last multiply (1799.64 to 1804.86), behind the load of row 3, and did not land "well before that": the first OP waited 0.5 us for it. The rest of the 1 us is in the 32 OP matmuls and their adds.

**The last stage: wrong, 9.8 forecast, 0.9 measured.** The base is sound: the old stalls left (one block alone gets 7.7 us for them), and block one's pitch of 3.39 us was seen at 3.15 to 3.40 in most unstalled heads. What failed is the step "Twice as many head ends", with the words "I cost it at nothing". Of its own exception, a VectorE piece ahead, it said "up to 0.7 us"; measured were up to 2.4 us at one end and 6.8 us of PE's waits at eight ends, and the last stage is 3.8 us shorter without them. One term was too small beside it: 1 us for the bias adds was 2.6. The 1 us for the burst of relus agrees with the 1.1 of relus_spread, as far as that run shows anything. Of the 8.9 us missing, 3.8 and 1.6 are thus accounted for; the rest came back only with all_mended, whose stage takes 123.8 us, where the forecast had 124.2 with 2 us of adds and relus in it.

What the forecast had against the term, 16 ends without a visible wait, came from the *undisturbed* middle of the old stage [rows 1]. Layer norm stood on VectorE there too, 7 us in the 59, but clear of the heads' ends. Groups of VectorE in that window, before:

```profile
L702 DVE BATCH_NORM_STATS2 s_st<-s_xr 128x6 f32<-128x512 f32 x7 | 4.5, 680 | 0.0
L687 DVE RECIPROCAL s_rc<-psO 128x4 f32<-128x4 f32 x8 | 1.5, 182 | 25.4 <-PE psO L592 25.4
```

VectorE stood idle for 25.4 us ahead of these eight reciprocals, so it was ready at each. The new order adds the layer norm of rows 0 and 1 of stage 15 and has twice the head ends, and at eight of them PE waited for the multiply; with the layer norm out of the way (dve_after_last) it waited once, for 0.3 us.

**The price of a pair: small, as forecast, and still too high.** 0.02 us was taken; 0.003, at most 0.012, was measured. Rival (a) named the outcome of the stage (a gain of about 1), and two of its three parts, the head ends (2 us forecast, 3.8 measured) and the adds (3, and 2.6 measured); its first part, 3.8 us for pairs, does not exist. Its 1848 did not come because the stages ahead of the last one gained 3.3 us more than the forecast.

**The feature product: the size wrong, the cause wrong.** 1 us was forecast for 128 columns in place of 64. The columns give nothing (0.9998), the waits relu by relu give 4.3 us ahead of the last stage by the marks of the changed kernel, 2.8 by fc_only's. The forecast counted such waits in the last stage and at the end only, though 4.2 us of the same idle time, in seven waits of up to 0.9 us, stood in the stages ahead. Its own sign for this, a last stage that starts other than before, is what showed it.

**The sum.** 25.6 us were forecast on the profiled execution; 20.5 were measured on it, 18.4 on medians of the cores' spans, 22.4 on the medians of time. The forecast's 1837.3, plus the 8.9 us missing in the stage, less the surplus of 3.3 ahead of it and of 0.9 at the end, is 1842.0; the profiled execution took 1842.4, an agreement to be read loosely, as the differences are medians over cores. That 1843 is inside the forecast's own 1831 to 1845 is in part luck: two errors of opposite sign.

**Rival (c)** was right on the mechanism (multiply, next head's product, scores) and wrong on how often: eight ends of 32 closed late, not all.

## What to carry to other kernels

When an order of work gets twice as many hand-overs through one bank, list what stands ahead of each hand-over on the small engine that performs it, in the *new* order; a stretch of the old profile in which the same work stood clear of the hand-overs says nothing about it. Moving that engine's bulk work behind the hand-over pays where the bound engine waits there and its product isn't urgent, and costs more than it gives where someone else waits for that product: try it in the stage, not in the kernel. And ask of a long stage first what its stalls are worth without the redesign: here moved steps alone gave the kernel before as much as two blocks did, and both together 1.8%.

## What the hardware showed that was not expected

- A row-half pair of matmuls of 64 rows by 256 columns costs about the same as half of one of 512 columns, stationary tiles reloaded: 672 more pairs made 1.9 us (8 at most).
- Shorter loads need not show: 104 loads of 118 ns became 103 ns, the ratio was 0.9998.
- A mean clock of 0.93 was one stretch of 10.3 us at 0.50 (1.2 GHz), which began in an idle stretch of 4.4 us and was over 7.7 us after its end; for the 92 us ahead, with waits of up to 2.4 us in them, the clock was 1.00. With the idle stretch cut to waits of 1.5 us (relus_spread) the clock was at 0.50 for 10.2 us all the same. Look at where the clock changes, not at its mean.
- A DMA transpose issued 0.4 to 1.1 us behind a store on the same queue landed 0.4 us behind that store on each core of all_mended and tail_op_first, and so took from 3.9 to 5.6 us.
